# A threshold taken from two neighbouring columns, the second half of x loaded ahead of the keys, and new orders of work, in a cross-attention and product-key expert kernel

### Which function is being tuned?

```python
# x (16,256,128); ctx (16,64,128)
h = layernorm(x)                                  # no scale, no shift
Q = h @ W_Q.T + b_Q; K = ctx @ W_K.T + b_K; V = ctx @ W_V.T + b_V    # 16 heads of 8
w = softmax(Q K^T / sqrt(8)) over the 64 context rows
x = x + (w V) @ W_O.T + b_O

h  = layernorm(x); xn = h * rsqrt(mean(h*h) + 1e-5) * norm_w
q  = (xn @ wq).reshape(B, T, 8, 2, 128)           # 8 routing heads, 2 sides
sim = q . keys                                    # 32 keys a side: s1, s2
top 16 of s1, top 16 of s2; all 256 sums s1[i] + s2[j]; top 16 of these = 16 of 1024 experts
hidden = gelu(xn . expert_down[idx]) * relu(final_scores)
x = x + sum over heads and the 16 experts of hidden * expert_up[idx]
```

### What does the change do?

- Loads: the second half of x (tiles 2 and 3) moves from ScalarE's DMA queue, where it stood between `for_kv` and `for_out`, to SyncE's queue, behind `for_q` and ahead of the keys.
- `set_up` of GpSimd is split in two; both parts stand in the same place, one behind the other.
- The cut: the margin was computed by VectorE in `sort` (one value for four heads: a reduce, a wait and a multiplication) and added in `find_rest` by a tensor_scalar with a per-partition operand. Now `sort` reduces to one maximum for each head, GpSimd multiplies it by -2^-20 in `pair_cands` and writes it into a ninth column of `next_best`, and `find_rest` adds the eighth and ninth column by a tensor_reduce. `lists_sorted` is now signalled by the reduce, one instruction later than before.
- The comparison for `not_top` waits for the sorted lists of side 0 alone, no longer for both.
- Every engine's order, the banks of all products, the order of the sums and of the stores, and the counts of the filler matmuls (`KEEP_WARM`) are new. Tile 0 goes first; it was tile 1.

```diff
-SUMMED = [[2, 3, 1, 0], [3, 0, 1, 2], [1, 3, 0, 2], [2, 1, 0, 3]]
+SUMMED = [[3, 1, 0, 2], [2, 0, 3, 1], [0, 1, 3, 2], [2, 0, 3, 1]]
 
-OUT_ORDER = [0, 1, 3, 2]
+OUT_ORDER = [2, 0, 1, 3]
 KEEP_WARM = {
-    ("kv", 0): 3, ("q", 1): 2, ("q", 2): 2, ("scores", 1, 0): 3, ("y", 1): 3,
+    ("kv", 0): 4, ("q", 0): 1, ("scores", 0, 0): 3, ("y", 0): 2,
...
-        next_best = sb("next_best", [P, TILES, RH, MAX8])
+        next_best = sb("next_best", [P, TILES, RH, MAX8 + 1])
         not_top = sb("not_top", [P, TILES, RH, NK])
-        top_sim = sb("top_sim", [P, TILES, 2])
-        below_top = sb("below_top", [P, TILES, 2])
+        top_sim = sb("top_sim", [P, TILES, RH])
         cut = sb("cut", [P, TILES, RH])
...
         @block.tensor
-            warm_up(); project_kv(0); project_kv(1); turn_y(1); project_q(1); score(1); turn_y(0); turn_y(2)
-            turn_y(3); project_q(2); project_q(3); turn_scores(1, 0); score(2); fold_keys(0); turn_scores(1, 1)
-            attend(1, 0); score(3); fold_keys(1); project_q(0); turn_scores(2, 0); attend(1, 1); turn_scores(2, 1)
-            score(0); turn_attn(1); attend(2, 0); project_out(1); turn_scores(3, 0); attend(2, 1); turn_scores(0, 0)
...
+            warm_up(); project_kv(0); turn_y(0); turn_y(1); project_q(0); score(0); turn_y(2); project_q(1)
+            project_kv(1); project_q(2); turn_scores(0, 0); score(1); turn_scores(0, 1); attend(0, 0); fold_keys(0)
+            fold_keys(1); attend(0, 1); turn_scores(1, 0); score(2); turn_y(3); turn_attn(0); turn_scores(1, 1)
+            turn_fold(); project_out(0); project_q(3); attend(1, 0); score(3); turn_scores(2, 0); turn_norm(0)
+            attend(1, 1); similarities(0); turn_scores(2, 1); attend(2, 0); turn_attn(1); turn_scores(3, 0)
+            attend(2, 1); project_out(1); turn_sims(0, 1); turn_sims(0, 0); turn_scores(3, 1); turn_attn(2)
+            attend(3, 0); project_out(2); turn_norm(1); attend(3, 1); similarities(1); turn_attn(3); hidden(1, 1)
+            turn_norm(2); pair(0, 6); project_out(3); similarities(2); lower(0, 6); hidden(0, 0); turn_norm(3)
...
+            lower(3, 2); pair(3, 0); mix(0, 0); lower(1, 1); pair(3, 3); lower(3, 0); mix(0, 1); pair(3, 1)
+            lower(3, 3); mix(2, 0); gather(1, 0, 4); lower(3, 1); gather(1, 0, TOTAL); mix(2, 1); gather(3, 1, 4)
+            gather(3, 0, 4); gather(1, 1, 4); gather(3, 0, TOTAL); mix(1, 0); gather(1, 1, TOTAL); gather(3, 1, TOTAL)
+            mix(3, 0); mix(1, 1); mix(3, 1)
             sp.dma_start(x_in[:, 0:BATCH_TILES, :], x_v[0]).then_inc(x_loaded[0], 16)
             sp.dma_start(for_q[:], for_q_in).then_inc(for_q_loaded, 16)
+            sp.dma_start(x_in[:, BATCH_TILES:, :], x_v[1]).then_inc(x_loaded[1], 16)
             sp.dma_start(keysT[:], keysT_in).then_inc(routing_loaded, 16)
             sp.dma_start(wqT[:], wqT_in).then_inc(routing_loaded, 16)
...
         @block.scalar
                 act.dma_start(for_kv[:], for_kv_in).then_inc(for_kv_loaded, 16)
-                act.dma_start(x_in[:, BATCH_TILES:, :], x_v[1]).then_inc(x_loaded[1], 16)
                 act.dma_start(for_out[:], for_out_in).then_inc(for_out_loaded, 16)
...
-            set_up(); copy_y(1); copy_q(1); copy_y(2); copy_y(3); copy_y(0); copy_q(2); copy_q(3); exps(1, 0)
-            exps(1, 1); copy_fold(); exps(2, 0); copy_q(0); copy_attn(1); exps(2, 1); exps(3, 0); exps(0, 0)
...
+            copy_y(0); set_up(); copy_q(0); copy_y(1); copy_y(2); copy_q(1); copy_q(2); exps(0, 0); exps(0, 1)
+            copy_fold(); exps(1, 0); copy_y(3); copy_attn(0); exps(1, 1); copy_sim_w(); copy_q(3); copy_x1(0)
+            copy_norm(0); exps(2, 0); copy_high(0); exps(2, 1); copy_sims(0); copy_attn(1); exps(3, 0)
...
         @block.gpsimd
                                                 pair_mask.unsqueeze(1).to_broadcast([P, PAIRS, 2]))
                 ins.then_inc(ones_ready, 1)
+
+            def set_up_bias():
+                pool.wait_ge(for_kv_loaded, 16)
                 pool.wait_ge(for_out_loaded, 16)
                 nc.gpsimd.tensor_tensor(bv_pairs[:], bv.rearrange("p (c a d) -> p c a d", a=2, d=DK),
...
                 n = RH // 2
                 pool.wait_ge(sims_ready[t], 1)
                 pool.wait_ge(lists_sorted[q][t], 1)
+                nc.gpsimd.tensor_scalar(next_best[:, t, hs, MAX8], top_sim[:, t, hs], -MARGIN, 1.0, ALU.mult, ALU.mult)
                 for s in range(2):
                     ins = nc.gpsimd.tensor_tensor(cands[:, t, hs, s * NK:(s + 1) * NK], sims[:, t, hs, s, :],
                                                   sorted8[:, t, hs, 1 - s, 0:1].to_broadcast([P, n, NK]), ALU.add)
...
-            root_in(0); set_up(); root_in(1); add_bias(2); add_bias(3); add_bias(0); round_spread(); add_bias(1)
-            root_attended(1); root_attended(2); outer(1, 7); pair_few(1, 1); split(1); root_attended(0); split(2)
-            pair_cands(1, 1); root_attended(3); pair_few(2, 0); pair_few(1, 0); split(0); pair_few(2, 1)
...
+            root_in(0); set_up(); set_up_bias(); root_in(1); add_bias(0); add_bias(1); add_bias(3); add_bias(2)
+            round_spread(); root_attended(0); split(0); pair_few(0, 1); root_attended(1); pair_cands(0, 1)
+            root_attended(2); pair_few(0, 0); outer(0, 7); split(1); pair_few(1, 1); root_attended(3); split(2)
...
         @block.vector
                 dve.wait_ge(sims_ready[t], 1)
                 for s in range(2):
                     for h in range(hs.start, hs.stop):
-                        k = step(nc.vector.max(sorted8[:, t, h, s, :], sims[:, t, h, s, :]))
+                        ins = nc.vector.max(sorted8[:, t, h, s, :], sims[:, t, h, s, :])
+                    k = [step(ins)] if s == 0 else k + [step(ins)]
                 dve.wait_ge(high_ready[t], 1)
-                dve.wait_ge(dve_step, k)
+                dve.wait_ge(dve_step, k[0])
                 p = products["sims", t]
                 ins = nc.vector.tensor_tensor(not_top[:, t, hs, :],
                                               p.ps.rearrange("p (h s k) -> p h s k", h=RH, s=2)[:, hs, 0, :],
                                               sorted8[:, t, hs, 0, 0:1].to_broadcast([P, RH // 2, NK]), ALU.is_lt)
-                ins.then_inc(lists_sorted[q][t], 1)
                 sorted_halves[t] = sorted_halves.get(t, 0) + 1
-                k = step(nc.vector.tensor_reduce(top_sim[:, t, q:q + 1],
-                                                 sorted8[:, t, hs, :, 0].rearrange("p h s -> p (h s)"), AX.X, ALU.max))
-                dve.wait_ge(dve_step, k)
-                if sorted_halves[t] == 2:
-                    dve.wait_ge(lists_sorted[1 - q][t], 1)
-                    dve.wait_ge(lists_sorted[q][t], 1)
-                ins = nc.vector.tensor_scalar(below_top[:, t, q:q + 1], top_sim[:, t, q:q + 1], -MARGIN, None, ALU.mult)
                 if sorted_halves[t] == 2:
                     ins.then_inc(p.done, 1)
+                dve.wait_ge(dve_step, k[1])
+                nc.vector.tensor_reduce(top_sim[:, t, hs], sorted8[:, t, hs, :, 0], AX.X,
+                                        ALU.max).then_inc(lists_sorted[q][t], 1)
 
             reached = {}
 
...
                                                                  cands[:, t, h, :], 0.0))
                 for h in heads:
                     dve.wait_ge(dve_step, reached[t, h])
-                    k = step(nc.vector.max(next_best[:, t, h, :], cands_rest[:, h, :]))
+                    k = step(nc.vector.max(next_best[:, t, h, 0:MAX8], cands_rest[:, h, :]))
                 dve.wait_ge(dve_step, k)
-                nc.vector.tensor_scalar(cut[:, t, hs], next_best[:, t, hs, MAX8 - 1], below_top[:, t, q:q + 1], None,
+                nc.vector.tensor_reduce(cut[:, t, hs], next_best[:, t, hs, MAX8 - 1:MAX8 + 1], AX.X,
                                         ALU.add).then_inc(cut_ready[q][t], 1)
 
...
-            norm_in(0); block_k(0); scale_in(1); norm_in(1); block_k(1); block_v(0); scale_in(0); scale_in(3)
-            block_v(1); scale_in(2); find_peak(1, 0); shift_scores(1, 0); find_peak(1, 1); shift_scores(1, 1)
-            find_peak(2, 1); shift_scores(2, 1); find_peak(2, 0); shift_scores(2, 0); find_peak(3, 0); find_peak(3, 1)
-            shift_scores(3, 0); shift_scores(3, 1); divide(1); find_peak(0, 0); shift_scores(0, 0); find_peak(0, 1)
...
+            norm_in(0); scale_in(0); scale_in(1); norm_in(1); block_k(0); block_v(0); scale_in(2); scale_in(3)
+            find_peak(0, 0); shift_scores(0, 0); find_peak(0, 1); shift_scores(0, 1); block_k(1); find_peak(1, 1)
+            shift_scores(1, 1); find_peak(1, 0); block_v(1); shift_scores(1, 0); divide(0); find_peak(2, 1)
+            find_peak(2, 0); shift_scores(2, 1); norm_attended(0); shift_scores(2, 0); scale_attended(0)
+            find_peak(3, 1); find_peak(3, 0); shift_scores(3, 1); shift_scores(3, 0); divide(1); sort(0, 1); divide(2)
```

(76 more changed lines are left out.)

19 lines of the change are left out of this document (removed).

### Where does the old version spend its time?

The page is one execution under the profiler, slowest core; times in us unless marked ns, Lnnn a source line. Parts: engine busy times, 40 slices in busy tenths (PEclk is TensorE's granted clock), DMA queues, the critical chain, the costliest instruction groups (busy, mean ns, idle before and its releaser), DMA issues.

```text
span 106.5 us, 1934 instructions; the slowest of 8 cores (101.8 to 106.5 us)
## 1 busy us (share of the span) xinstructions
PE 90.4 (85%) x572; PEld 62.1 (58%) x572; DVE 78.9 (74%) x317; ACT 66.5 (62%) x100; POOL 56.9 (53%) x107
## 2 busy tenths in 40 slices
PE   5997169999999997959968683989598899999991
PEld 2453046888978886528615331626374267789990
DVE  1360591998827889998999999669999887449741
ACT  1331025252567897799898997799687998952000
POOL 1120642000209799969469993299970883688000
PEclk9999755999999999999999999589999999999999
DMA  2998970000000000000000000000000000000001
GB/s 62 174 283 298 326 221 15 0 6 0 3 0 6 0 0 0 3 3 3 6 0 0 0 0 0 0 0 0 0 3 0 0 6 0 0 0 0 25 25 49
DMA packets 2281, 4.04 MB, mean 38 GB/s; under 512 B 224, under 2 KB 1632, under 8 KB 2144
## 3 DMA queue, kind: packets, MB, share of 16 engines
q1 hardware_dynamic: 1712, 3.41, 11.4%
q10 hardware_dynamic: 560, 0.53, 1.8%
HBM read 3.67 MB, written 0.26 MB: 37 GB/s over the span
## 4 chain that ended last, share of the span: by engine, by line
PE 40%; DVE 36%; issue 11%; POOL 5%; DMA 3%; ACT 1%; DVEq 0%; POOLq 0%
DVE scores L928 9%; PE psum L446 8%; DVE cands_rest L898 7%; PE psum L493 7%; PE psum L481 5%; DVE next_best L902 5%; PE psum L456 4%; DVE sorted L864 4%; PE psum L390 4%; PE psum L376 3%; DMA x_in<-in_x 3%; DVE best L889 3%; PE psum L366 2%; POOL scores L737 2%; DVE not_top L868 2%
## 5 line engine op out<-in xcount | busy, mean ns | idle before, releaser
L629 ACT ACTIVATE below<-psum,cut 128x1024 bf16<-128x1024 f32 x28 | 30.6, 1118 | 6.1 <-PE psum L446 5.0
L446 PE MATMUL psum<-spread,simsT 128*128 128x512 f32 x56 | 20.1, 460 | 4.4 <-DVE scores L928 2.9
L928 DVE SCALAR_TENSOR_TENSOR scores<-psum,scores 128x1024 f32<-128x1024 f32 x16 | 19.5, 1219 | 4.5 <-PE psum L456 3.9
L456 PE MATMUL psum<-below,below_ident 128*128 128x512 bf16 x56 | 16.7, 394 | 3.4 <-ACT below L629 3.3
L755 POOL TENSOR_TENSOR probsT<-probsT,kept 128x1024 f32<-128x1024 f32 x6 | 14.2, 2373 | 7.2 <-issue 3.7
L446 PEld LDWEIGHTS psum<-spread,simsT 128*128 128x128 f32 x56 | 9.6, 199 | 10.2 <-DVE scores L928 6.2
L456 PEld LDWEIGHTS psum<-below,below_ident 128*128 128x128 bf16 x56 | 4.1, 101 | 11.0 <-ACT below L629 8.0
L680 POOL TENSOR_TENSOR rstd<-var_eps,neg_half 128x1 f32<-128x1 f32 x4 | 2.2, 554 | 15.3 <-DVE var_eps L803 15.3
L436 PE MATMUL psum<-xnT,downT 128*128 128x128 f32 x64 | 8.6, 280 | 0.0
L436 PEld LDWEIGHTS psum<-xnT,downT 128*128 128x128 f32 x64 | 7.8, 191 | 1.5 <-ACT simsT L613 0.9
L390 PEld LDWEIGHTS psum<-v_blocks,probsT 128*128 128x128 f32 x64 | 7.8, 191 | 0.7 <-issue 0.5
(11 more groups left out here) (93 smaller groups left out, 178.4 us busy)
## 6 DMA issues: line engine op xcount, KB each, us to landing
wqT<-in_wqT SPq DMA_DIRECT2D x1, 1024.0 KB, 9.5
spread_f<-in_spread SPq DMA_DIRECT2D x1, 512.0 KB, 12.4
downT<-in_downT SPq DMA_DIRECT2D x1, 512.0 KB, 13.4
up<-in_up SPq DMA_DIRECT2D x1, 512.0 KB, 14.2
keysT<-in_keysT SPq DMA_DIRECT2D x1, 256.0 KB, 6.5
out<-spread_f SPq DMA_DIRECT2D x4, 64.0 KB, 1.6
for_kv<-in_for_kv ACTq DMA_DIRECT2D x1, 195.5 KB, 3.0
for_out<-in_for_out ACTq DMA_DIRECT2D x1, 192.0 KB, 9.7
```

What stands on the lines that cost most here:

```text
L446: mm = pe.matmul(ps[:, s * BANK:(s + 1) * BANK], simsT[:, t, h, :], spread[:, s * BANK:(s + 1) * BANK], start=True, stop=False, skip_group ...
L456: mm = pe.matmul(bank(b + s), below_ident[:], below[:, b // 2, s * BANK:(s + 1) * BANK], start=False, stop=True, skip_group_check=True)
L629: nc.scalar.activation(below[:, p.bank // 2, :], p.ps[:], ACT.Relu, scale=-1.0, bias=cut[:, t, h:h + 1]).then_inc(below_ready[p.bank // 2], 1)
L928: ins = nc.vector.scalar_tensor_tensor(total, p.ps[:], 0.0, total, ALU.max, ALU.add)
```

### How fast was the old version?

| what | value |
|---|---|
| time, median of 3 runs | 108.1 us (107.64 to 108.66) |
| the profiled execution's own time | 108.4 us |
| its span, slowest core | 106.5 us (all cores 101.8 to 106.5) |
| mean granted TensorE clock, slowest core / quickest core | 0.952 / 0.983 |
| busy: TensorE / VectorE / ScalarE / GpSimd | 90.4 / 78.9 / 66.5 / 56.9 us |
| second x on ScalarE's queue: issued at / from issue to landing | 1.20 us / 5.1 us |
| share of the chain that ended last: TensorE / VectorE / issue / GpSimd | 40% / 36% / 11% / 5% |

### What happened to the run time?

Change in run time: -11.0%.

The changed kernel took 97.31 us (median of 4 runs, 96.04 to 104.41), the kernel before 108.35 us in the same comparison: a ratio of 0.890, 95% interval 0.877 to 0.903. On another chip it took 96.07 us against 104.71 us, ratio 0.921 (0.915 to 0.928). In the run of 104.41 us one core had a span of 102.5 us and a mean clock of 0.917; the other seven had 93.4 to 96.0 us.

The account below looks back on a forecast made before the run. It took the front, VectorE's stretch with the cuts and TensorE's gapless tail to set the time: 108.1 - 3 (front) - 2 (cut) - 1 (feeding) + 1 (tail) = 103.1 us, range 99.9 to 106.3 us.

Parts of the forecast that it names:

- for_out lands 3 to 4 us earlier: Front: for_out lands at 7.5 to 8.5 us, not about 11.4; first peak of scores starts near 10 us, 3 to 4 us earlier.
- The earlier start is worth 3 us net: Front: earlier peak plus an estimated 0.5 us of TensorE's clock, less some given back to TensorE's own work: net 3 us.
- The new orders have no term of their own in the front: New orders counted only as 1 us from feeding in the middle, about 1 us longer tail, and a danger of running dry.
- The cut is worth 2 us: Middle: margin operations leave VectorE and the cut becomes a small reduce; 3.3 us less busy, some 2 us of it gained.
- Better feeding in the middle returns 1 us: 60 to 70 us, with clock 0.84 and TensorE idle for 3 us: better feeding could return 1 us.
- The tail is about 1 us longer: Tail: gives nothing; the new order leaves about 1 us more gathers behind the last lowered head.
- The rival: Middle: TensorE runs dry, clock falls for two more stretches, front's gain lost, ends at 110 us; slower by over 1%: 0.07.

### Why was the prediction wrong?

It said faster, and that was right; it said 103.1 us with a range down to 99.9, and the kernel took 97.3 us. ScalarE's marks of what is below the cut (`find_below`) divide the time. On the slowest core the kernel gained 8.6 us up to the first mark (43.9 to 35.3 us), where the prediction had 3. From first to last mark it gained 2.6 us, where it had 3, and behind the last mark it lost 0.8 us, where it had 1. The miss of 5.8 us lies in the front. Step by step:

- **for_out lands 3 to 4 us earlier, since the second x is no longer ahead of it, and the first peak of scores follows.** Right: the load was there at 8.07 us and not 11.46, and the peak started at 10.90 us and not 13.77. In passing it read the new order of VectorE as having the blocks of v ahead of that peak; only the first of the two is.
- **The earlier start is worth 3 us net, with some 0.5 us of TensorE's clock in it.** This is the step that failed. It priced the front by the delay of one load, and two larger things were missing: what the new orders do between the first peak and the first mark, and what the clock costs behind a late load. On cores with a clock of 1, the old orders with the new loads and the new cut have the first similarities at 27.1 us and the first mark at 37.8 us, the whole change has them at 23.4 and 33.0 us: 4.8 us that belong to the orders. As for the clock, the cores of the kernel before that used for_out at 8.5 to 8.9 us kept a clock of 1 and had their first mark at 39.1 to 39.3 us; those that used it at 10.6 to 11.5 us had half the clock from 13 to 16 us and the first mark at 43.1 to 43.9 us. How the 4 us and more divide between load and clock was not separated in that kernel. In the changed one it was: with only the second x put back ahead of for_out it rose from about 96 to 104.0 us (100.6 to 105.9 by run), and a core whose load came 3.2 us later had its similarities 10.3 us later, because TensorE, busy for only 0.49 of the 4 us from 9 to 13, then ran at half clock past 27 us. With 12 filler matmuls in that stretch the clock stayed at 1 and the time was 98.3 us; a core whose load came at 10.29 us had its similarities at 25.5 us, where 10.71 us without fillers gave 33.4 us.
- **The new orders have no term of their own in the front.** The prediction counted them as better feeding of the middle, as a longer tail and as a danger. On top of the new loads and the new cut they gave 6 us: old orders with new loads and cut took 102.3 us (ratio 0.983), the whole change 96.1 us (ratio 0.921). By themselves, with the old loads and the old cut, they took 109.5 us against 104.5, 3.7% slower. There too the cores with a clock of 1 were faster than such cores of the kernel before (median span 99.4 against 101.2 us); the time was set by cores whose clock fell, with spans of 105.8 to 109.3 us.
- **The cut is worth 2 us, by the busy time that leaves VectorE.** The busy time fell as it was reckoned (78.9 to 75.5 us), and the stretch of the marks shortened by about what the cut and the feeding were given together. The mechanism was missing: the old addition's 420 ns was a mean of about 0.23 us and of waits for GpSimd. It took up to 1.3 us in the kernel before and up to 2.27 us in the new orders, and in the long cases it ended to within 0.03 us with the GpSimd instruction that was running. So the old cut would have cost much more in the new orders: with it put back there the kernel took 103.2 us, 7 us more. Putting back the form of that addition alone cost 2.6 us. The remaining 4.5 us came with the margin's work on VectorE, the later comparison and the clock drops that followed; these were not taken apart, but on a core whose clock stayed at 1 the remainder is 2.7 us (spans of 99.2 and 96.5 us). The Trainium skill, in "SBUF — State Buffer", section "Who interferes with whom", says that a tensor_scalar can enter a mode which takes the port pair that VectorE shares with GpSimd and that the later of the two then blocks for the whole instruction, while a tensor_reduce never contends on trn2. The traces agree: 2.27 us for the tensor_scalar, 0.16 us for the tensor_reduce beside the same GpSimd instruction.
- **Better feeding in the middle returns 1 us.** The clock from 60 to 70 us is 1.00 and no longer 0.84, and first to last mark shortened by 2.6 us, the cut's gain included. But the new orders add nothing here: with the new loads and the new cut alone the clock was already 1.00 and the marks took 48.9 us, as in the whole change.
- **The tail is about 1 us longer.** Right: 0.8 us.
- **The rival, TensorE running dry in the middle and the clock falling so that it ends at 110 us.** It did not happen to the whole change. Its time is near that of the new orders without the other two parts, 109.5 us, but there the slowest core had its half clock in the front, from 15 to 25 us.

The main cause of the measured gain is that the first mark comes 8.6 us earlier (43.9 to 35.3 us on the slowest core). The new orders shorten the way there by 4.8 us, the earlier for_out keeps TensorE's clock up on the way, and behind it ScalarE, which now sets the pace, is busy for 46.3 of the 48 us from 36 to 84. The cut without waits for GpSimd lets VectorE deliver the thresholds in time for that. Taking out the loads costs 8 us by the medians, the cut 7 us, the orders 6 us, from a kernel of 96 us; the whole gain on the other chip is 8.6 us. The parts don't add up, since each is worth most when the others are there. The loads work through the clock: with the old loads in the changed kernel, cores with a clock of 1 have a median span of 93.9 us, where the changed kernel has 93.6. These are also the cores on which the load came earlier, so the 0.3 us are a lower bound on what the late load costs without the clock.

What stays open: which of the new orders shortens the front. The orders of five engines, the banks and the counts of fillers were only exchanged together. Open is also why the kernel before took 108.35 us on the first chip and 104.5 to 104.7 us on two others, while the changed one takes about the same on both chips where it was run. On the first chip five of eight cores of the kernel before ran at a clock of 0.83 up to 20 us, with for_out used at 10.6 to 11.5 us; the other three, with 8.5 to 8.9 us, had 1.00 and spans 3 to 5 us shorter. A more punctual load on the other chips would explain it, but no trace of the kernel before was taken there. Nor is the changed kernel free of the clock's fall: in one of its eight runs a core had a mean clock of 0.917 and a span of 102.5 us, much like the late cores with the old loads (0.918 and 104 us). No trace shows when its load came.

### What carries over to other kernels?

When TensorE stands idle early behind one load, don't price the delay alone: look at the granted clock behind the idle stretch, and compare cores of one execution, which often are trials of an early and a late load. When a tiny VectorE instruction has a mean well above its minimum, look up what GpSimd was running in the long cases and whether both end together; another form of the same arithmetic may not wait at all. And a new order can't be judged apart from the waits that it was made for: here the same orders made the kernel 4% slower with the old loads and cut, and 6% faster with the new ones (0.921 over 0.983). When a program's time is that of its slowest core, look at the cores whose clock held as well: they were faster with the new orders in both cases.
